# The experts' last four output tiles in two parts: three of seven contraction blocks before group 0, four inside its first steps

### What does this kernel compute?

```python
xn = _layernorm(x)                       # x: [4, 256, 512], 1024 tokens
s = mamba2_block(xn)                     # in_proj, conv, silu, chunked scan, gate, group norm, out_proj
                                         # 128 heads of 64 in 8 groups of 16

def _L0_ffn_ref(hid, gate_w, u, g, d):   # 16 experts of 56, top 2
    ...
    gate_out = (x @ g.T).reshape(bs, NUM_EXPERTS, INTER)
    up_out = (x @ u.T).reshape(bs, NUM_EXPERTS, INTER)
    h = jax.nn.silu(gate_out) * up_out
    d_r = d.reshape(H, NUM_EXPERTS, INTER)
    out = jnp.einsum('bei,hei,be->bh', h, d_r, w)
    return out.reshape(B, S, H)

g = _silu(_L0_ffn_ref(xn, ...))
x = x + s * g
```

### What does the change do?

The last four output tiles (tokens 512 to 1023) are no longer made whole in the lead-in. `experts_first` does blocks 0 to 2 of a tile (9 matmuls) into the bank `pr[t]`, at the places where the whole tiles stood, in the order 0, 3, 1, 2; `experts_last` adds blocks 3 to 6 (12 matmuls) to the same bank at the end of steps 0 to 3 of group 0. `out_tanh` and `gate_out` of these tiles move to the ends of the same steps on ScalarE and VectorE; the tanh is written straight into `part`, and the gate product is made there in place. `y_hi` of pairs 3 to 6 in the first half of group 0 waits until all eight tiles are done, since it overwrites the blocks that they read. The number of matmuls and of elementwise instructions stays the same.

```diff
--- before.py
+++ after.py
@@ -534,6 +534,28 @@
                 for f in range(NF):
                     mm = product((sc[:, :], ob[:, :])[t % 2], yT_hi[:, f, t * P:(t + 1) * P], yT_lo[:, f, t * P:(t + 1) * P],
                                  wo_hi[:, f, :], wo_lo[:, f, :], f == 0, f == NF - 1)
+                mm.then_inc(S["fo"], 1)
+
+
+
+            def experts_first(t):
+                if t == 0:
+                    pe.wait_ge(S["flo"], NF + 3)
+                    pe.wait_ge(S["fau"], 4 * NF)
+                elif t == 3:
+                    pe.wait_ge(S["fg"], 4)
+                else:
+                    pe.wait_ge(S["gm"], at(0, 0, 2, 2))
+                for f in range(3):
+                    product(pr[t][:, :], yT_hi[:, f, t * P:(t + 1) * P], yT_lo[:, f, t * P:(t + 1) * P],
+                            wo_hi[:, f, :], wo_lo[:, f, :], f == 0, False)
+
+            def experts_last(t):
+                if t == 0:
+                    pe.wait_ge(S["flo"], 2 * NF)
+                for f in range(3, NF):
+                    mm = product(pr[t][:, :], yT_hi[:, f, t * P:(t + 1) * P], yT_lo[:, f, t * P:(t + 1) * P],
+                                 wo_hi[:, f, :], wo_lo[:, f, :], False, f == NF - 1)
                 mm.then_inc(S["fo"], 1)
 
             def cumulate():
@@ -739,12 +761,13 @@
             channel_block(-1, 1, ("x", 0))
             expert_weights(1, 6)
             channel_block(-1, 1, ("x", 1))
-            experts_out(1, 0)
+            experts_first(0)
             for s in range(5, NJ):
                 step(-1, 1, s, False)
-                experts_out(1, s - 4)
+                experts_first((3, 1, 2)[s - 5])
             for s in range(4):
                 step(0, 0, s, False)
+                experts_last(s)
             step(0, 0, 4, False)
             with nc.tensor.Fori(0, G - 1) as g:
                 for s in range(5, NJ):
@@ -803,9 +826,14 @@
 
             def out_tanh(i):
                 act.wait_ge(S["fo"], i + 1)
-                if i >= 2:
-                    act.wait_ge(S["fg"], i - 1)
-                nc.scalar.activation(thg[:, i % 2, :], (sc[:, :], ob[:, :])[i % 2], ACT.Tanh, scale=0.5).then_inc(S["fot"], 1)
+                if i >= 4:
+                    act.wait_ge(s_gout[i - 4], 16)
+                    dst, src = part[:, i - 4, :], pr[i - 4][:, :]
+                else:
+                    if i >= 2:
+                        act.wait_ge(S["fg"], i - 1)
+                    dst, src = thg[:, i % 2, :], (sc[:, :], ob[:, :])[i % 2]
+                nc.scalar.activation(dst, src, ACT.Tanh, scale=0.5).then_inc(S["fot"], 1)
 
             def expert(e):
                 expert_tanh(e)
@@ -943,6 +971,8 @@
 
             def y_hi(g, half, j):
                 act.wait_ge(S["yg"], at(g, half, NJ, j + 1))
+                if isinstance(g, int) and g == half == 0 and 3 <= j < NF:
+                    act.wait_ge(S["fo"], NTT)
                 act.wait_ge(S["o"], at(g, half, NJ, -4 if j < 4 else 0))
                 nc.scalar.activation(yT_hi[:, j, :], xc[:, j, :], ACT.Copy).then_inc(S["yhi"], 1)
 
@@ -994,9 +1024,10 @@
 
             for s in range(4, NJ):
                 step(-1, 1, s, False)
-                out_tanh(s)
-            for s in range(5):
+            for s in range(4):
                 step(0, 0, s, False)
+                out_tanh(4 + s)
+            step(0, 0, 4, False)
             with nc.scalar.Fori(0, G - 1) as g:
                 for s in range(5, NJ):
                     step(g, 0, s)
@@ -1158,10 +1189,9 @@
                 if i == 0:
                     dve.wait_ge(S["scr"], 2 * 16)
                     dve.wait_ge(S["cs_T"], 2)
-                if i >= 4:
-                    dve.wait_ge(s_gout[i % 4], 16)
-                nc.vector.scalar_tensor_tensor(out=part[:, i % 4, :], in0=thg[:, i % 2, :], scalar=1.0,
-                                               in1=(sc[:, :], ob[:, :])[i % 2], op0=ALU.add, op1=ALU.mult
+                src = part[:, i - 4, :] if i >= 4 else thg[:, i % 2, :]
+                bank = pr[i - 4][:, :] if i >= 4 else (sc[:, :], ob[:, :])[i % 2]
+                nc.vector.scalar_tensor_tensor(out=part[:, i % 4, :], in0=src, scalar=1.0, in1=bank, op0=ALU.add, op1=ALU.mult
                                                ).then_inc(S["fg"], 1)
 
 
@@ -1459,9 +1489,9 @@
 
             for s in range(4, NJ):
                 step(-1, 1, s, False)
-                gate_out(s)
             for s in range(4):
                 step(0, 0, s, False)
+                gate_out(4 + s)
             for s in range(4, 7):
                 step(0, 0, s, False)
             with nc.vector.Fori(0, G - 1) as g:
```

### What does the profiler show before the change?

How to read it: one execution, slowest core, us unless ns; L and a number is a source line. 1 busy time by engine, 2 the same in 40 slices (tenths; PEclk the granted TensorE clock), 3 DMA queues, 4 the chain that set the end, 5 groups by cost and what they waited for, 6 DMA issues and landing times.

```text
span 1619.7 us, 28500 instructions
## 1 busy us (share of the span) xinstructions
PE 1599.7 (99%) x8500; PEld 1268.2 (78%) x8500; DVE 1410.6 (87%) x1652; ACT 1197.0 (74%) x2305; POOL 959.1 (59%) x594
## 2 busy tenths in 40 slices
PE   9999989999999999999999999999999999999998
PEld 6777767877778777887778878787788777877776
DVE  7735799889898899889898899889898899889987
ACT  4523888778787877878787877877887878778772
POOL 6422355666566655765575655666666656656563
PEclk9999999999999999999999999999999999999999
DMA  5233344433443335334443435333443444434432
GB/s 169 79 117 134 108 140 152 138 128 129 138 154 128 126 119 177 118 132 131 150 147 112 138 125 166 129 121 131 145 152 109 148 132 146 137 114 154 157 133 83
DMA packets 83719, 216.48 MB, mean 134 GB/s; under 512 B 10576, under 2 KB 12880, under 8 KB 83424
## 3 DMA queue, kind: packets, MB, share of 16 engines
q1 hardware_dynamic: 83264, 214.15, 40.0%
q10 hardware_dynamic: 288, 0.30, 0.1%
HBM read 209.43 MB, written 4.98 MB: 132 GB/s over the span
## 4 chain that ended last, share of the span: by engine, by line
PE 88%; DVE 6%; issue 2%; ACT 2%; POOL 1%; DMA 0%; ACTq 0%; DVEq 0%; SPq 0%; POOLq 0%
PE pj L450 16%; PE pj L452 15%; PE pj L451 15%; PE pr L450 9%; PE pr L451 8%; PE pr L452 8%; PE sc L670 7%; PE sc L674 3%; PE tb L659 3%; DVE conv L1321 2%; DVE wo_lo L1385 1%; PE pr L648 1%; PE tb L683 1%; ACT decay L928 1%; DVE xc L1335 1%
## 5 line engine op out<-in xcount | busy, mean ns | idle before, releaser
L1028 POOL TENSOR_TENSOR w_lo<-stg,w_hi 128x512 fp32r<-128x512 f32 x316 | 494.9, 1567 | 335.3 <-ACT w_hi L902 262.7
L450 PE MATMUL pj<-xT_hi,w_hi 128*128 128x512 f32 x1208 | 477.4, 395 | 9.8 <-DVE conv L1321 5.3
L452 PE MATMUL pj<-xT_hi,w_lo 128*128 128x512 f32 x1208 | 470.9, 390 | 0.0
L451 PE MATMUL pj<-xT_lo,w_hi 128*128 128x512 f32 x1208 | 470.4, 389 | 0.0
L1321 DVE SCALAR_TENSOR_TENSOR conv<-pj,par,conv 128x510 f32<-128x510 f32 (+2 forms) x480 | 357.9, 746 | 77.7 <-ACT conv L910 64.4
L928 ACT ACTIVATE decay<-decay,dtg 128x256 f32<-128x256 f32 (+1 forms) x1024 | 379.0, 442 | 0.0
L1063 POOL TENSOR_TENSOR xc<-xc,thg 128x512 f32<-128x512 f32 x128 | 203.1, 1587 | 188.1 <-DVE xc L1372 187.8
L1069 POOL TENSOR_TENSOR sqsum<-sqsum,sq 128x512 f32<-128x512 f32 x112 | 218.1, 1948 | 113.7 <-ACT sq L954 110.3
L450 PEld LDWEIGHTS pj<-xT_hi,w_hi 128*128 128x128 f32 x1208 | 226.7, 188 | 68.0 <-issue 15.7
L452 PEld LDWEIGHTS pj<-xT_hi,w_lo 128*128 128x128 f32 x1208 | 226.8, 188 | 48.1
L451 PEld LDWEIGHTS pj<-xT_lo,w_hi 128*128 128x128 f32 x1208 | 226.9, 188 | 45.1
(11 more groups left out here) (182 smaller groups left out, 2005.9 us busy)
## 6 DMA issues: line engine op xcount, KB each, us to landing
stg<-wstream SPq DMA_DIRECT2D x387, 256.0 KB, 2.7
decay<-cs_scr SPq DMA_DIRECT2D x128, 768.0 KB, 4.3
acc<-hid SPq DMA_DIRECT2D x8, 256.0 KB, 5.0
out<-acc SPq DMA_DIRECT2D x8, 256.0 KB, 2.0
dt_scr<-decay SPq DMA_DIRECT2D x1, 1024.0 KB, 6.3
gate_scr<-part SPq DMA_DIRECT2D x4, 256.0 KB, 2.0
dtg<-dt_scr SPq DMA_DIRECT2D x16, 64.0 KB, 4.0
stg<-hid SPq DMA_DIRECT2D x4, 256.0 KB, 4.0
```

The lines of the kernel that those rows point to most:

```text
L450: nc.tensor.matmul(dst, hi_w, hi_x, start=first, stop=False)
L451: nc.tensor.matmul(dst, hi_w, lo_x, start=False, stop=False)
L452: return nc.tensor.matmul(dst, lo_w, hi_x, start=False, stop=last)
L1028: nc.gpsimd.tensor_tensor(w_dest(n, 1), stg[:, s % RING, :], f32(w_dest(n, 0)), ALU.subtract).then_inc(S["wl"], 1)
```

### How fast was the old version?

| | |
|---|---|
| median of three runs | 1622.42 us (1621.36 to 1623.8) |
| the profiled execution's own time | 1622.23 us |
| its span in the trace | 1619.7 us |
| TensorE busy | 1599.7 us, 99% |
| VectorE busy | 1410.6 us, 87% |
| ScalarE busy | 1197.0 us, 74% |
| GpSimd busy | 959.1 us, 59% |
| chain that ended last | TensorE 88%, VectorE 6%, issue 2%, ScalarE 2% |
| granted TensorE clock | 1.0 |

### What did the forecast say?

TensorE bounds the lead-in, VectorE group 0's first steps: step 1 about 5.5 us earlier, less 2.0 for three gate products, about 3.5, less a little for hand-offs: 3.1 us gain, 1619.3 us, range 1617.0 to 1622.0.

### Did it help?

The edit hardly moved the run time (-0.19%).

The changed kernel took 1620.35 us (median of 20 runs) beside 1622.88 us for the kernel before (median of 20 runs on the same chip). The ratio of the mean times is 0.9981, with a 95% interval from 0.9974 to 0.9988: 3.1 us less, between 1.9 and 4.2 (the medians differ by 2.5 us). The profiled execution took 1618.6 us, with a span of 1616.4 us against 1619.7 before.

What follows compares the result with a forecast made beforehand.

Steps and rivals of the forecast that it cites:

- the 0.2% bound: Whole kernel: a gain of 3.2 us; faster by over 0.2% had chance 0.45, within it 0.46, slower 0.09.
- Main cause: Lead-in to group 0: 48 matmuls, 10.9 us, leave the stretch TensorE bounds and go where it has gaps.
- They fit there: Steps 0 to 3 of group 0: TensorE's added 2.72 us per step fit, 10.3 us in a 10.9 us VectorE step.
- Not all 10.9 us come back: Lead-in: group 0 starts about 8.7 us earlier on TensorE, step 1's products only about 5.5 us earlier on VectorE.
- a wait before the B-C products: Lead-in: TensorE reaches these products at 151.15, but B and C rows are ready only at 153.42; 2.3 us lost.
- the chain of tap, products, tanh and last product between ScalarE and VectorE: Each x block, up to step 1: these run in turn, so VectorE comes only about 5.5 us earlier.
- The moved gate products: Group 0 from step 1, VectorE full: three more gate products lengthen its chain by 2.0 us, leaving about 3.5.
- The size of a gate product: VectorE, steps 0 to 3 of group 0: each moved gate product takes 0.68 us.
- The lead reaches the end: From step 4 on: the steps keep their order, so the lead lasts to the kernel's end.
- The way to slower: Lead-in keeps its old pace through the ScalarE-VectorE chain; four gate products add 2.7 us: 1625.1 us; slower had chance 0.09.

### Why was the prediction right?

The forecast was a gain of 3.1 us that just misses the 0.2% bound (3.2 us); measured was a ratio of 0.9981 (0.9974 to 0.9988), which is 3.1 us. The absolute time, 1620.35 us against the 1619.3 forecast, lies in the stated range. The mechanism is the forecast one, but that the numbers agree to a tenth of a microsecond is partly luck, as two terms that the forecast left out show below: TensorE's clock, and the moved tanh.

**Main cause.** 48 matmuls of 0.227 us, 10.9 us, left a stretch that TensorE bounded and went into one where VectorE set the pace and TensorE had gaps. From 146 to 250 us TensorE's idle time fell from 8.51 to 4.73 us; this 3.8 us is the lead that VectorE shows at step 5 (3.75 us), and 3.3 us of it is there at the end (span 1616.4 against 1619.7). With only the tanh and gate products moved and the matmuls left, the kernel was slower than before (1.0017 times, 2.8 us); the move of the matmuls alone is worth 5.5 us at step 5.

**They fit there.** The prediction gave TensorE 10.3 us of work in a VectorE step of 10.9. Measured were 10.29 us for TensorE (its transposes in the changed kernel stand that far apart) and 10.6 to 11.0 for VectorE (gate products at 184.84, 195.80, 206.82, 217.44). With 36 of the 48 matmuls left out, 8.2 us of work, VectorE came only 0.4 us further. A TensorE without idle time is thus not by itself the bound: what counts is which engine waits when work is taken away.

**Not all 10.9 us come back.** The prediction took 2.3 us for a wait before the B-C products and held that the chain of tap, products, tanh and last product between ScalarE and VectorE would keep the rest. Measured: a wait of 2.00 us, one of 0.71 us, group 0 8.4 us earlier on TensorE (forecast 8.7, where its own terms give 10.9 - 2.3 = 8.6) but step 1 only 5.39 us earlier on VectorE (forecast 5.5). The hand-offs as the limit were tested from both sides. With 24 further matmuls left out of the lead-in, 5.4 us of work, nothing was gained; a clock of 0.50 of full for 3 us took part of it, so this only rules out that TensorE's work sets the lead-in by 5 us. The firmer test: with the tap of a step's second x block put ahead of the tanh of its first one on ScalarE, the changed kernel came 2.2 us further ahead in the trace and took 1617.3 us (0.9963 of the time before), while the same exchange in the kernel before changed nothing (0.9998). This piece of the mechanism is the one that most easily goes wrong: counting the work that left TensorE, 10.9 us, or the start of group 0, 8.4 us, would have given more than twice the gain.

**The clock, which has no term in the forecast.** Of the changed kernel's 20 executions ten have a mean granted clock of 0.998 and a median of 1621.03 us, 1.9 us below the median before; nine have 0.999 and 1618.31 us, 4.6 us below. The forecast gain of 3.1 us lies between the two, and the measured one is a mean over both. The 42 executions of the kernel before that were timed beside the experiments all have 0.999 or 1.0. Where the clock fell in the ten is not shown, as the traced execution is one of the nine. The kernel with 24 matmuls fewer in the lead-in has 0.998 in all ten executions, and its trace has the fall right behind the wait before the B-C products: half the clock for about 3 us, which by an estimate from its windows lowers the mean over 1616 us by 0.001. With the exchange on ScalarE that wait is 0.62 us instead of 2.00, and none of five executions has 0.998; the kernels that keep the wait of 2 us, without the gate products or with 36 matmuls fewer behind it, have 0.998 in three of ten and two of seven. This makes the wait that the change opens the likely cause, but it is argued and not shown.

**The moved gate products, and the tanh beside them.** The prediction charged 2.0 us for three gate products behind step 1. The lead did fall from 5.39 to 3.58 us at step 4, 1.8 us. Moving tanh and gate products without the matmuls cost 1.9 us at step 4, of which 0.5 us stood already at step 1: the moved tanh lies on ScalarE ahead of the tanh that step 1's gate product waits for. The forecast had no term of its own for it. But leaving them out of the changed kernel gave 1.9 us at step 4 and only 0.5 us at step 5: TensorE's 10.29 us per step stood right behind. As a term of the sum, taken beside the others, the 2.0 us were sized well; as a price that could be had back in the changed kernel they would be wrong by 1.5 us. The prediction gave TensorE's 10.3 us and did not draw this from it.

**The size of a gate product.** It took 0.67 us in the full steps, as forecast, with one operand in PSUM. The last product of an x block, with both operands in SBUF, took 1.79 us there, and 0.68 us in the lead-in. The long ones started while GpSimd worked; the taps, which read a bank in PSUM, did not get longer beside it:

```profile
198.29 1.68 POOL L1059 TENSOR_TENSOR w_lo<-stg,w_hi 128x512 fp32r<-128x512 f32 x1 [1.09 <-ACT w_hi L930]
...
202.38 1.68 POOL L1094 TENSOR_TENSOR xc<-xc,thg 128x512 f32<-128x512 f32 x1 [2.40 <-DVE xc L1402]
```

```profile
198.75 2.30 DVE L1351 SCALAR_TENSOR_TENSOR conv<-pj,par,conv 128x510 f32<-128x510 f32 x3
...
202.81 1.79 DVE L1365 SCALAR_TENSOR_TENSOR xc<-thx,conv 128x512 f32<-128x512 f32 x1
```

The Trainium skill, "GPSIMD Engine Reference", section Specifications, says that GpSimd shares its SBUF interfaces with VectorE and contends with VectorE instructions that have two SBUF inputs. These rows agree with it. Whether the moved gate products would have been longer from SBUF is not shown: no run put them there, and the one at 195.21 ran while GpSimd was idle (194.74 to 195.91).

**The lead reaches the end.** Mostly: 3.75 us at step 5 of group 0, 3.27 us at the last gate product of the kernel. The other 0.5 us went in small steps over the groups; nothing was run on them.

**The way to slower** (2.7 us for four gate products, if the lead-in keeps its pace) had about the right price: with the elementwise work moved and the lead-in as long as before, the kernel took 1625.8 us beside 1623.5. It did not come about since the lead-in did shorten.

### What carries over to other kernels?

When work is moved from a stretch that one engine bounds into another engine's stretch, the gain is not the work moved but how far the next limit behind it lets the chain come forward: follow the first few instructions of each engine by hand, from their rows, to the point where the receiving stretch begins. Round trips between two engines that cost nothing beside a full third one become the limit when that one is relieved; the same exchange of two instructions was worth nothing before and 2.2 us after. Where a stretch has two engines within a few per cent of each other, a busy share of 100% on either proves nothing: take work away from each in turn. And a change that opens a wait on TensorE can cost clock behind it in some executions, so the clock of every execution is worth a look beside the one that was traced.

### What did the runs show of the hardware?

Six times within the loop VectorE waits ahead of a gate product for nothing that the profile shows (8.6 us in all), as here in the kernel before:

```profile
441.59 0.69 DVE L1364 SCALAR_TENSOR_TENSOR thg<-thg,pj 128x512 f32<-128x512 f32 x1 [1.52 <-issue]
```

In the traced execution of the changed kernel without the experts' last four gate products the same place had twice that:

```profile
439.54 0.69 DVE L1394 SCALAR_TENSOR_TENSOR thg<-thg,pj 128x512 f32<-128x512 f32 x1 [3.24 <-issue]
```

There its lead over the kernel before fell from 3.8 to 2.05 us at once and never came back; one such event is about half as large as the effect of the change. The executions of one kernel spread over more than 4 us (1617.89 to 1622.4 for the changed one), and positions in the trace ahead of the loop tell effects of 0.3 us apart that the times can't. What lies behind the wait was not looked into.

TensorE's clock was granted in full through the waits of 2.00 and 0.71 us in the traced execution of the changed kernel. In the kernel with 24 matmuls fewer in the lead-in it fell after two waits, 1.26 us before 148.80 and 1.97 us before 153.77:

```profile
155.00:158.00 3.00, 3.00 (x9) 2.40 (x8) 2.64 (x5) 1.82 (x5) 0.66 (x1) 0.50 0.60 201
```

Columns are the window, the time, the busy times of TensorE, its weight loads, VectorE, ScalarE and GpSimd, then the granted clock (0.50 of full is 1.2 GHz), the DMA share and GB/s. TensorE had been at work again since 153.77 and had its full clock back by 159 us. The Trainium skill, "TensorE: Matmul & The Clock Gate", section "Part 1: The HAM clock gate", describes this as a gate that is released by activity and stands at 1.2 GHz when idle. The trace agrees, in that the lower level came behind idle time and went with work.
